# Idle products of zeros ahead of the first attention's scores by query, and new merge orders

### What is the reference?

```python
x = x + tanh(g_xattn[0]) * L0_xattn(_layernorm(x), ctx, ctx, Wc, bc)      # 16 heads, 4 key groups
x = x + tanh(g_ffn[0])   * L0_ffn(_layernorm(x), w_gate, w_up, w_down)    # silu(gate)*up, 2 of 4 kept
x = x + tanh(g_xattn[1]) * L1_xattn(_layernorm(x), ctx, ctx)              # 32 heads, 8 key groups
x = x + tanh(g_ffn[1])   * L1_ffn(_layernorm(x), gate_w, gate_b, w1, w2, w3, sw1, sw2, sw3)
# L1_ffn: 8 experts and one shared, inner width 176, the two best experts per token
```

### What was edited?

The count of idle products ahead of the scores by query of the first attention now depends on the stream and on the half of the heads (`rows00` is stream 0, half 0). Before, each stream had 2 ahead of its first half and none ahead of its second. After, stream 0 has 4 and 3, and stream 1 has 2 and 0: five more products in all, from four to nine. The second attention keeps 2 ahead of the first half. All four merge orders are new.

```diff
-IDLE_PRODUCTS = {"start": 16, "queries": 2, "rows": 2, "max_row": 1, "outputs": 0, "turned": 0, "mixed": 0, "normed": 0,
+IDLE_PRODUCTS = {"rows00": 4, "rows01": 3, "rows10": 2, "rows11": 0,
+                 "start": 16, "queries": 2, "rows": 2, "max_row": 1, "outputs": 0, "turned": 0, "mixed": 0, "normed": 0,
                  "gates": 0, "kept": 0, "experts": 0}
 ORDER = {
     "PE": (
-        "010000100100001010110110110110100101001111101000011110100001010010010010001110001001110111011111"
-        "010010000101100010111001111010101000001100111101101111"
+        "100001000100010011101101110010100101001111101000011110100001010000010100011101001011011101011111"
+        "010010000101110001001101111010011000001010111111001111"
     ),
     "Pool": (
-        "v0v1uvukkkkvkuvku0kvlkk1lc010101"
+        "cvk01vuvvvukkvkuk0kukk1ll0k10101"
     ),
     "DVE": (
-        "0001011010k1001000011111100000000011011110100101000000100111011111111110000000111110110000100101"
-        "1111r10000000001111100a1a10aa0110aa0aabbabb1100b1b1b1b0000b11011011101011101"
+        "000k10110100101100010111100000000011011101011000100000010011111111111110000000111110110000001011"
+        "1111r1000000000111a1100a1100a110a0ababaabba0110bb110b10b010b1010111101101101"
     ),
     "Act": (
-        "01ik0g01u10u000000u1101111u101000101101100110100111000000100001101111111010000000100111111001100"
-        "10010101110111011"
+        "10kig001uu10u000000001011110u1100100101101100111000111000000100010111011111010000000100111010111010"
+        "01010101110110111"
     ),
 }
...
                     if part == 0:
-                        if t == 0:
+                        if L == 0:
+                            keep_clock(score_bank(b, slot), IDLE_PRODUCTS[f"rows{b}{t}"])
+                        elif t == 0:
                             keep_clock(score_bank(b, slot), IDLE_PRODUCTS["rows"])
```

More of the change, by code:

```diff
@@ L29 @@
     "PE": (
-        "010000100100001010110110110110100101001111101000011110100001010010010010001110001001110111011111"
-        "010010000101100010111001111010101000001100111101101111"
+        "100001000100010011101101110010100101001111101000011110100001010000010100011101001011011101011111"
+        "010010000101110001001101111010011000001010111111001111"
     ),
     "Pool": (
-        "v0v1uvukkkkvkuvku0kvlkk1lc010101"
+        "cvk01vuvvvukkvkuk0kukk1ll0k10101"
     ),
     "DVE": (
-        "0001011010k1001000011111100000000011011110100101000000100111011111111110000000111110110000100101"
-        "1111r10000000001111100a1a10aa0110aa0aabbabb1100b1b1b1b0000b11011011101011101"
+        "000k10110100101100010111100000000011011101011000100000010011111111111110000000111110110000001011"
+        "1111r1000000000111a1100a1100a110a0ababaabba0110bb110b10b010b1010111101101101"
     ),
     "Act": (
-        "01ik0g01u10u000000u1101111u101000101101100110100111000000100001101111111010000000100111111001100"
-        "10010101110111011"
+        "10kig001uu10u000001011110u1100100101101100111000111000000100010111011111010000000100111010111010"
+        "01010101110110111"
     ),
```

### What did one profiled run look like?

How to read it: one execution, slowest core, us unless ns; L and a number is a source line. 1 busy time by engine, 2 the same in 40 slices (tenths; PEclk the granted TensorE clock), 3 DMA queues, 4 the chain that set the end, 5 groups by cost and what they waited for, 6 DMA issues and landing times.

```text
span 110.0 us, 1967 instructions; the slowest of 8 cores (107.1 to 110.0 us)
## 1 busy us (share of the span) xinstructions
PE 90.7 (82%) x487; PEld 64.3 (58%) x490; DVE 68.1 (62%) x190; ACT 60.5 (55%) x118; POOL 30.9 (28%) x48
## 2 busy tenths in 40 slices
PE   3995897895898698969969899887849939999990
PEld 1343664461786575858626445333748929988990
DVE  3389895405409999885679974271474558647551
ACT  2334767787184335423324978856763795475610
POOL 2050399995992570002020000001007041000000
PEclk9999859999999999999999999999975996799999
DMA  1989996000039999600000000000000000000002
GB/s 41 228 186 171 273 386 227 6 0 3 0 74 350 424 402 405 124 0 0 3 0 0 0 0 6 0 0 0 0 0 0 3 3 0 6 0 0 0 0 95
DMA packets 4778, 9.39 MB, mean 85 GB/s; under 512 B 272, under 2 KB 3904, under 8 KB 4512
## 3 DMA queue, kind: packets, MB, share of 16 engines
q0 software_dynamic: 1888, 4.87, 15.2%
q1 hardware_dynamic: 2624, 4.14, 14.2%
q10 hardware_dynamic: 256, 0.27, 0.7%
HBM read 6.58 MB, written 0.26 MB: 62 GB/s over the span
## 4 chain that ended last, share of the span: by engine, by line
PE 60%; ACT 14%; issue 13%; DVE 9%; DVEq 0%; ACTq 0%
PE bank L549 9%; PE bank L561 9%; PE bank L540 8%; PE bank L569 6%; PE bank L652 6%; PE bank L641 5%; ACT pt L443 5%; PE bank L556 4%; PE bank L629 3%; ACT L373 3%; PE bank L593 3%; PE bank L551 2%; PE bank L614 2%; PE bank L783 1%; ACT qt L432 1%
## 5 line engine op out<-in xcount | busy, mean ns | idle before, releaser
L891 DVE TENSOR_REDUCE mx<-bank 128x4 fp32r<-128x512 f32 x24 | 15.3, 685 | 5.9 <-PE bank L629 5.9
L341 POOL TENSOR_TENSOR rs<-ve,neg_half 128x1 f32<-128x1 f32 x8 | 4.8, 594 | 47.2 <-DVE ve L861 47.2
L443 ACT ACTIVATE pt<-bank 128x512 f32<-128x512 f32 x24 | 12.6, 604 | 3.0 <-PE bank L641 3.0
L540 PE MATMUL bank<-zeros 128*128 128x512 bf16 x33 | 12.0, 477 | 1.9 <-DVE zeros L824 1.9
L569 PE MATMUL bank<-cst,hid 128*128 128x128 f32 x42 | 7.2, 283 | 5.5 <-DVE hid L1072 3.9
L629 PE MATMUL bank<-k,qt 96*128 96x256 f32 (+1 forms) x32 | 9.9, 389 | 2.1 <-DVE qt L884 1.4
L641 PE MATMUL bank<-qt,k 100*128 100x512 f32 (+1 forms) x24 | 10.7, 502 | 1.2 <-ACT pt L443 0.7
L332 POOL TENSOR_TENSOR up_lo<-staged,up_hi 128x1024 fp32r<-128x1024 f32 x4 | 9.5, 2363 | 6.0 <-ACT up_hi L402 6.0
L549 PE MATMUL bank<-w_r,at_hi 128*128 128x352 f32 x32 | 10.0, 400 | 0.0
L561 PE MATMUL bank<-w_r,at_lo 128*128 128x352 f32 x32 | 9.3, 377 | 0.0
L569 PEld LDWEIGHTS bank<-cst,hid 128*128 128x128 f32 x42 | 4.8, 142 | 7.5 <-issue 7.2
(11 more groups left out here) (118 smaller groups left out, 182.3 us busy)
## 6 DMA issues: line engine op xcount, KB each, us to landing
w_r<-in_w POOLq DMA_DIRECT2D x1, 3168.0 KB, 10.5
staged<-in_w_up SPq DMA_DIRECT2D x4, 512.0 KB, 10.9
w_r<-in_w POOLq DMA_DIRECT2D x1, 1536.0 KB, 7.5
down_f<-in_w_down SPq DMA_DIRECT2D x2, 512.0 KB, 11.9
x<-in_x SPq DMA_DIRECT2D x2, 128.0 KB, 3.2
wc_f<-in_wc_t SPq DMA_DIRECT2D x1, 256.0 KB, 5.8
out<-x SPq DMA_DIRECT2D x2, 128.0 KB, 1.7
par<-in_params SPq DMA_DIRECT2D x1, 206.0 KB, 4.8
```

Source lines behind the costliest of these rows:

```text
L443: act.activation(pt[b][:, g, :], score_bank(b, SLOT_OF[L][SCORES, g])[:, :], ACT.Exp, scale=float(HD[L]) ** -0.5).then_inc(q["exp"], 1)
L540: pe.matmul(bank[:, :], zeros[:, 0:P], zeros[:, :], start=True, stop=True)
L891: dve.tensor_reduce(mx[b][:, t, own * part:own * (part + 1), 0:ng], s, AX.X, ALU.max, negate=True)\
```

### How long did it take before?

| | before |
|---|---|
| median of 3 runs | 111.86 us (111.82 to 112.15) |
| the profiled execution's own time | 111.51 us |
| its span, slowest core (core 4) | 110.0 us |
| spans of the 8 cores | 107.1 to 110.0 us |
| mean granted TensorE clock: core 4, core 6, core 7, the others | 0.953, 0.969, 0.998, 0.984 |
| busy: PE, PEld, DVE, ACT, POOL | 82%, 58%, 62%, 55%, 28% |
| chain that ended last, share of the span: PE, ACT, issue, DVE | 60%, 14%, 13%, 9% |

### Faster or slower?

Run time went up by 3.0%.

The changed kernel takes 115.26 us (median of 6 runs, 114.31 to 115.51) against 112.00 us for the kernel before, run beside it. The ratio is 1.030, with an interval of 1.0248 to 1.0351: 3% slower. Executions in which a whole die ran slower, or which took over 1.5% longer than the fastest of their kernel, are left out of the ratios, so a ratio need not be the quotient of the two medians.

What follows compares the result with a forecast made beforehand. It took the clock to bound TensorE where the change acts first, and a chain of TensorE's to bound the end. 111.86 - 0.3 (front) - 0.3 (last part) = 111.26 us; predicted 111.3, 8 in 10 between 109.8 and 112.9.

Steps and rivals of the forecast that it cites:

- The front: Start through first attention: queries about 1.6 us later, scores no longer waiting for keys, clock kept; counted as 0.3 us gained.
- if the clock holds: Condition on the 0.3 us gain at the start: TensorE's granted clock does not fall there.
- the exponentials: First attention: expected within half a microsecond of their old place, VectorE's total ahead of the maxima being the same.
- The way to slower: Longer wait ahead of first queries drops the clock, five products cost about double, scores late: 1 us, 112.9 us; slower 0.30.
- The gain of at most 0.6 us from keeping the clock in the first attention: TensorE at 8 to 16 us: losing no clock there is worth at most about 0.6 us.
- The last part: One more stream 0 expert ahead of TensorE's wait for stream 1's shared hidden: up to 0.6 us, counted as 0.3.
- if its bank is free: Condition on the gain at the end: the bank of the expert moved ahead of the wait is free by then.
- the clock loss in this part: Core 4's clock loss near the end, where it ends 3 us behind core 7: begins at an earlier wait, left in.

### Why was the prediction wrong?

It said 111.3 us, within 109.8 to 112.9, and faster at even chances; the kernel took 115.26, against 112.00 before.

**The main cause.** VectorE's new order puts the splitting of the keys (about 2 us of work, and it has to wait for the keys and constants to arrive) ahead of stream 0's variance and queries. So TensorE gets its first queries at 10.21 us in the median of the cores instead of 7.96, stands idle for 1.2 to 3.4 us behind its starting products, and on five of eight cores its granted clock then falls to half for some or all of the time between 10 and 16 us. The latest core reaches the first feed-forward products at 31.80 us instead of 29.06. With the letter of that step moved alone, the kernel before became 1.4% slower (0.15% to 2.63%); with it moved back, and one letter of GpSimd's that waits for it, the changed kernel came from 1.030 to 1.008 of the time before; and with the idle time filled by ten more products of zeros, the queries as late as ever, it fell from 115.18 to 112.66 us on the same chip. The five added products have a part in it: taken back alone, with the split and the fallen clock left, they brought the kernel to 1.011.

**The front, counted as a gain of 0.3 us "if the clock holds": this step failed.** Its pieces were right where the condition was met. The queries were put 1.6 us late (2.25 in the median, since the split itself waits 0.30 to 1.15 us for the rounded keys or the constants), and the exponentials at about their old place if the clock held. The three cores that kept it have their first scores by key at 16.1 to 16.6 us and their gates at 28.6 to 29.3, near the 27.9 to 29.1 of before, when seven of eight cores lost the clock a little later. But the sum was made for such a core. Idle time that TensorE had not had before was laid right behind its start, and the windows of the kernel before already showed what can follow thin work: TensorE 0.56 to 0.71 us busy in the 2 us from 10 to 12 us on seven of eight cores, and the clock of those seven at 0.50 to 0.57 from 14 to 16 us. On core 4 these two windows read (TensorE's busy time behind the comma, the clock third from the end):

```profile
10.00:12.00 2.00, 0.64 (x5) 0.52 (x5) 2.00 (x6) 0.82 (x2) 0.00 (x0) 1.00 0.99 172
14.00:16.00 2.00, 2.00 (x9) 1.65 (x9) 2.00 (x4) 1.43 (x2) 2.00 (x3) 0.50 1.00 378
```

The time is that of the slowest of eight cores, so it is enough that some lose the clock.

**The way to slower was the right one and mis-sized.** It was named as the longer wait ahead of the first queries, which lets the clock fall "as before", so that the five products run at about twice their price: 1 us in all, 112.9 us. The kernel lost 3.3 us. On the two slowest cores the clock fell about 3 us earlier than on the slowest core before (near 10 us instead of 13) and so caught more work than the five products: on core 1 eight turned queries took 1.51 us instead of 0.87, four idle products 1.93 instead of 1.04, four scores 1.42 instead of 0.74, and stream 1's eight turned queries 1.43 instead of 0.87. With the later start, that core reaches its first gates 3.4 us after the slowest core of the kernel before. The Trainium skill ("TensorE: Matmul & The Clock Gate", Part 1 on the clock gate) describes the array's default as half rate, released by activity; the trace agrees: on core 1 the clock stood at 0.50 from 10 to 16 us, behind the idle time, and was back at 1.00 from 17 us, with TensorE at work since 10.64 us.

**The gain of at most 0.6 us from keeping the clock in the first attention** did not come, since five of eight cores lost the clock ahead of it. In the old orders the seven products of stream 0, in place of two, brought the first gates 0.56 us earlier (27.97 against 28.53 us in the median), close to that bound, but the kernel was then 1.0102 of the time before (1.0 to 1.0205), so even there the time did not follow.

**The last part, counted as 0.3 us,** showed no gain: with the old front and the new orders behind it the kernel takes 0.9994 of the time before (0.9935 to 1.0054, too wide to exclude 0.3 us). The condition "if its bank is free" is the step that failed. The expert put in front of the wait for stream 1's shared hidden values needs an earlier expert's hidden values to be written first, and TensorE waits for those instead. The 1.92 us that this order was to shorten was the slowest core's: before the change six of eight cores waited 1.64 to 1.68 us, after it seven of eight wait 1.89 to 1.91. Nor did the clock loss in this part stay as it was, as the prediction assumed: two cores had it before between 80 and 96 us, and all eight have it after between 82 and 99. From the first gates to the last product the median core takes 1.08 us longer (77.59 against 76.51 us); the slowest does not (78.88 against 79.00).

**What stays open.** The idle time and the clock that falls behind it explain the larger part, by the split moved both ways and the idle time filled. How the rest divides is not shown: with the split moved back 0.8% remains (0.25% to 1.43%), with the five products taken back 1.1%, with both taken back 1.3% in an interval that holds zero, and the products added alone to the kernel before cost 1.0%. These do not add up. One reading is that the late queries, the fallen clock and the five products act on the same stretch, so that taking any one away gives back most of the loss. It fits the traces: at half clock the two slowest cores needed 21.1 to 21.3 us from the first queries to the first gates, and six cores with the old counts 19.4 to 20.6; but that is one execution of each. The other new orders of the front have a share too: with the split moved back and the new counts the first gates come at 29.32 us in the median, with the same counts in the old orders at 27.97. TensorE's wait for stream 1's queries, 0.73 to 1.75 us with the split moved back, is a candidate for it that was not tested by itself. The size of the delay at a held clock is uncertain as well: with the idle time filled the kernel is 0.3% above the one before by the medians and 2.35% by the ratio.

### What carries over to other kernels?

When a change moves work ahead of TensorE's first real input, add up the idle time that it opens between the products that hold the clock and that input. Here queries 2 us later cost 0.1 to 0.7 us at the first gates on the three cores that kept the clock and 3.2 to 3.3 us on the two that lost it throughout, counted from the median core of the kernel before. Here idle products gave time back where they stood in the idle time itself; those behind it ran at half rate on the cores that had lost the clock. On eight cores, read the fate of every core, not the mean: the slowest sets the time, and the same program kept or lost its clock from core to core. Read a wait on every core too before counting it as a gain: here the slowest core waited 1.92 us where six of eight waited 1.64 to 1.68.

### What did the runs show of the hardware?

In the profiled execution of the changed kernel TensorE's granted clock fell to half behind idle time of 1.97 to 3.44 us on five cores and stayed up behind 1.20, 2.62 and 2.84 us on three, so the length of the idle time alone did not tell which. In a second profiled execution of the same kernel four cores lost the clock between 10 and 16 us (idle 2.43 to 3.13 us) and four kept it (1.66 to 3.13 us). In both, the cores that kept it reached the gates at 28.42 to 29.71 us, those that lost it for a part of that time at 29.76 to 30.53, and the two of each execution that had half the clock from 10 to 16 us at 31.70 to 31.95. Ten more products of zeros in the idle time kept it up there on all eight. In the last part of the changed kernel the clock fell behind a wait of 1.89 to 1.91 us on all seven cores that had it, and stayed up behind 1.66 us on the eighth.
